# Transposing the image columns of the attention probabilities on TensorE instead of by DMA

**Profile.** The page is one execution under the profiler, slowest core; times in us unless marked ns, Lnnn a source line. Parts: engine busy times, 40 slices in busy tenths (PEclk is TensorE's granted clock), DMA queues, the critical chain, the costliest instruction groups (busy, mean ns, idle before and its releaser), DMA issues. The chain is left out here.

```text
span 768.9 us, 21760 instructions
## 1 busy us (share of the span) xinstructions
PE 644.1 (84%) x7947; PEld 522.4 (68%) x7947; DVE 555.7 (72%) x1612; ACT 551.6 (72%) x1347; POOL 504.3 (66%) x612
## 2 busy tenths in 40 slices
PE   2599297799999999998999989765419999999994
PEld 2599264588888788877788778654306777776774
DVE  6885356578999999997999979885445665555651
ACT  0977156699999888887899879763237777676770
POOL 7846513477778888988889887877541454454455
PEclk9799789899999999999999999997559999999998
DMA  8964539999989999998999888976126577766333
GB/s 287 235 171 94 166 66 156 148 162 174 157 160 166 164 174 163 180 169 154 166 159 188 173 151 150 172 125 121 45 55 154 122 160 156 155 117 107 57 35 36
DMA packets 286970, 110.55 MB, mean 144 GB/s; under 512 B 242350, under 2 KB 282011, under 8 KB 286608
## 3 DMA queue, kind: packets, MB, share of 16 engines
q1 hardware_dynamic: 275600, 98.42, 68.1%
q0 software_dynamic: 11264, 10.74, 8.4%
HBM read 34.29 MB, written 24.15 MB: 76 GB/s over the span
## 5 line engine op out<-in xcount | busy, mean ns | idle before, releaser
L1873 POOL DMA_INDIRECT out<-y,tok x56 | 89.3, 1594 | 106.2 <-DVE y L1846 105.3
L1531 POOL TENSOR_TENSOR pp<-p,pp 128x384 f16<-128x384 f32 x144 | 129.7, 915 | 29.5 <-ACT pp L1381 27.1
L1854 DVE TENSOR_TENSOR h<-g,h 128x432 f16<-128x432 f32 x96 | 58.4, 608 | 84.8 <-ACT h L1815 84.4
L692 PE MATMUL pj<-xt,wqkvh 128*128 128x256 f16 x648 | 110.3, 281 | 6.8 <-DVE qk L912 5.3
L912 DVE SCALAR_TENSOR_TENSOR qk<-pj,qk 128x512 f16<-128x512 f32 x108 | 73.6, 682 | 23.0 <-ACT qk L1346 23.0
L1580 POOL DMA_INDIRECT xg_d<-rows,sli x64 | 65.2, 1018 | 34.3 <-DVE sli L1196 19.4
L692 PE MATMUL pj<-xt,wqkvl 128*128 128x256 f16 x432 | 85.1, 280 | 0.0
L1381 ACT ACTIVATE pp<-p 128x384 f16<-128x384 f32 x144 | 73.9, 540 | 10.0 <-DMA pt<-pp 9.8
L1363 ACT ACTIVATE p<-sps,nm 128x144 f32<-128x144 f32 (+1 forms) x216 | 66.8, 397 | 17.6 <-POOL pp L1531 17.3
L1346 ACT ACTIVATE qk<-pj 128x512 f16<-128x512 f32 x108 | 68.2, 631 | 15.3 <-PE pj L692 14.6
L1363 ACT ACTIVATE p<-ptp,nm 128x144 f32<-128x144 f32 (+1 forms) x216 | 68.1, 423 | 12.8 <-DVE nm L883 11.6
(11 more groups left out here) (245 smaller groups left out, 2094.2 us busy)
## 6 DMA issues: line engine op xcount, KB each, us to landing
stage<-in_L_ffn_w SPq DMA_DIRECT2D x16, 384.0 KB, 5.8
xg_d<-zbuf SPq DMA_DIRECT2D x8, 588.0 KB, 6.6
stage<-in_L_ffn_w SPq DMA_DIRECT2D x8, 576.0 KB, 5.0
vi<-vimg_d SPq DMA_DIRECT2D x96, 32.5 KB
stage<-in_L_ffn_w SPq DMA_DIRECT2D x16, 192.0 KB, 5.7
hin<-in_txt SPq DMA_DIRECT2D x16, 192.0 KB
hres<-in_txt SPq DMA_DIRECT2D x16, 192.0 KB, 4.2
out<-h SPq DMA_DIRECT2D x16, 192.0 KB
```

The lines of the kernel that those rows point to most:

```text
L692: mm = pe.matmul(bank[:, t * 256:(t + 1) * 256], (wqkvh, wqkvl)[w][:, b, c:c + P], xt[:, q, e, :], start=i == 0, stop=i == 4)
L1531: g.tensor_tensor(pl[:, u % NPB, :, :], p32[:, u % 2, :, IT:SEQ], ph[:, u % NPB, :, :], ALU.subtract).then_inc(S["pll"], 1)
L1854: v.tensor_tensor(h16[:, par, 1, m, c], g32[:, q % 2, :], h16[:, par, 0, m, c], ALU.subtract).then_inc(S["hld"], 1)
L1873: g.indirect_dma_start(out, bass.IndirectOffsetOnAxis(ap=tok[0:n, 1 - par, u, :], axis=0), y2[0:n, 1 - par, u, :], None, compute_op=ALU.ad ...
```

**Timings so far.**

| | us |
|---|---|
| median of 3 runs | 773.08 |
| profiled execution | 770.93 |
| its span | 768.9 |
| TensorE busy | 644.1 (84%) |
| VectorE busy | 555.7 (72%) |
| ScalarE busy | 551.6 (72%) |
| GpSimd busy | 504.3 (66%) |

**Task.**

```
h = tok(x)                               # 32 x 16 x 192
h = concatenate([h, txt], axis=1)        # 32 x 144 x 192
a = layernorm(h)
Q, K, V = a @ W_Q, a @ W_K, a @ W_V      # 12 heads of 64
soft = softmax((Q @ K.T + causal) / sqrt(64))
h = h + (soft @ V) @ W_O
h = h + moe(layernorm(h))                # 8 experts, top 2, capacity 1.5
```

**Modification.** The seventh block of a unit leaves `pp`/`pt` and the DMA transpose. It lies in a tile of its own (`pq`); TensorE transposes it into the free end of the unit's score bank, from float16 column 864 on, and VectorE copies it to `pti`, from which P times V reads it. The score bank is given to the next scores only after this copy. The orders of all engines within a step are new, those of the last step too.

```diff
-        pp = sb("pp", [P, NPB, 7, P], F16, att)
+        pp = sb("pp", [P, NPB, 6, P], F16, att)
+        pq = sb("pq", [P, NPB, P], F16, att)
         ph, pl = pp[:, :, 0:3, :], pp[:, :, 3:6, :]
-        pi = pp[:, :, 6, 0:6 * IT].rearrange("p n (r t c) -> p n t r c", r=3, t=2)
-        pt = sb("pt", [P, NPB, 7, P], F16, att)
+        pi = pq[:, :, 0:6 * IT].rearrange("p n (r t c) -> p n t r c", r=3, t=2)
+        pt = sb("pt", [P, NPB, 6, P], F16, att)
+        pti = sb("pti", [P, NPB, P], F16, att)
...
+        sbanh = [b[:, :].bitcast(F16) for b in sps] + ptp
+        IC = 2 * 3 * SEQ
...
                 wait(pe, "exd", 8 * p + 2 * d - 2)
+                if isb(p):
+                    wait(pe, "pie", 8 * (p - 2) + 2 * d - 2)
...
+            def turn_i(off, u):
+                p = s - off
+                if not live(p) or not isb(p):
+                    return
+                wait(pe, "pli", 8 * (p - 2) + u + 1)
+                wait(pe, "pie", 8 * (p - 2) + u + 1 - 4)
+                pe.transpose(sbanh[u % 4][:, IC:IC + P], pq[:, u % NPB, :], ident[:, :]).then_inc(S["pit"], 1)
...
                 if isb(p):
+                    wait(pe, "pie", 8 * (p - 2) + u + 1)
                     for w in range(2):
-                        pe.matmul(ops[:, z:z + 195].rearrange("p (r d) -> p r d", r=3), pt[:, u % NPB, 6, :],
+                        pe.matmul(ops[:, z:z + 195].rearrange("p (r d) -> p r d", r=3), pti[:, u % NPB, :],
                                   vi[:, j, :, w, g, :], start=w == 0, stop=False)
...
+            def evac_i(off, u):
+                p = s - off
+                if not live(p) or not isb(p):
+                    return
+                wait(v, "pit", 8 * (p - 2) + u + 1)
+                wait(v, "pvd", 8 * p + u + 1 - NPB)
+                v.tensor_copy(pti[:, u % NPB, :], sbanh[u % 4][:, IC:IC + P]).then_inc(S["pie"], 1)
...
-                wait(a, f"ptt{u // 2 % 2}", 16 * (turns(p, u) - 1))
+                wait(a, "pit", 8 * (p - 2) + u + 1 - NPB)
                 a.activation(pi[:, u % NPB, 0, :, :], p32[:, u % 2, :, 0:IT], ACT.Copy).then_inc(S["phi"], 1)
...
                 wait(sp, "pll", 8 * p + 2 * v + 2)
-                if isb(p):
-                    wait(sp, "pli", 8 * (p - 2) + 2 * v + 2)
                 wait(sp, "pvd", 8 * p + 2 * v + 2 - NPB)
```

More of the change, by code:

```diff
@@ L834, in step_pe @@
             if s < TAIL:
-                pv(2, 3)
-                item(1, 7)
+                item(1, 8)
+                turn_i(2, 7)
+                merge(3, 0)
+                item(1, 9)
+                merge(3, 1)
+                transpose_x(0)
                 scores(1, 1)
-                item(1, 8)
-                merge(3, 1)
                 pv(2, 4)
-                item(1, 9)
-                transpose_x(0)
+                turn_i(1, 0)
+                turn_i(1, 1)
                 pv(2, 5)
-                scores(1, 2)
@@ L845, in step_pe @@
                 item(0, 0)
                 item(0, 1)
+                scores(1, 2)
+                turn_i(1, 2)
+                item(0, 2)
                 pv(2, 6)
                 pv(2, 7)
-                item(0, 2)
+                item(0, 3)
+                turn_i(1, 3)
                 count(4)
+                item(0, 4)
                 scores(1, 3)
-                item(0, 3)
-                item(0, 4)
-                transpose_r(3)
-                pv(1, 0)
-                pv(1, 1)
@@ L857, in step_pe @@
-                item(0, 5)
+                pv(1, 0)
+                item(0, 5)
+                turn_i(1, 4)
+                turn_i(1, 5)
+                pv(1, 1)
+                transpose_r(3)
+                item(0, 6)
+                scores(0, 0)
+                item(0, 7)
+                pv(1, 2)
+                pv(1, 3)
                 router(3)
[L859 to L862, removed]
-            else:
[L864 to L871, removed]
@@ new lines, in step_pe @@
+                turn_i(1, 6)
+            else:
+                item(1, 8); turn_i(2, 7); merge(3, 0); turn_i(1, 0); scores(1, 1); item(1, 9); pv(2, 4); pv(2, 5)
+                turn_i(1, 1); transpose_x(0); scores(1, 2); merge(3, 1); item(0, 0); turn_i(1, 2); pv(2, 6)
+                item(0, 1); turn_i(1, 3); pv(2, 7); item(0, 2); scores(1, 3); pv(1, 0); turn_i(1, 4); item(0, 3)
+                count(4); pv(1, 1); turn_i(1, 5); item(0, 4); transpose_r(3); scores(0, 0); pv(1, 2); pv(1, 3)
+                router(3); turn_i(1, 6); item(0, 5); pv(1, 4); pv(1, 5); turn_i(1, 7); merge(2, 0); scores(0, 1)
+                turn_i(0, 0); turn_i(0, 1); merge(2, 1); pv(1, 6); pv(1, 7); turn_i(0, 2); item(0, 6); item(0, 7)
+                scores(0, 2); pv(0, 0); turn_i(0, 3); scores(0, 3); pv(0, 1); count(3); turn_i(0, 4); item(0, 8)
+                item(0, 9); turn_i(0, 5); pv(0, 2); transpose_r(2); pv(0, 3); router(2); merge(1, 0); turn_i(0, 6)
+                merge(1, 1); turn_i(0, 7); pv(0, 4); pv(0, 5); count(2); pv(0, 6); pv(0, 7); transpose_r(1); router(1)
+                merge(0, 0); merge(0, 1); count(1); transpose_r(0); router(0); count(0)
@@ L1235, in step_dve @@
             if s < TAIL:
+                norm(2, 1)
+                top(4)
+                next_ids(5)
+                low(1, 7)
+                shift(4)
                 top_at(4)
-                rowmax(1, 0)
                 rowmax(1, 1)
-                low(1, 6)
-                place_img(5, 0)
-                chosen(4)
-                keep_k(1)
-                low(1, 7)
-                one_hot(4)
-                inv(2, 1)
-                place_img(5, 1)
-                norm(2, 1)
@@ L1266, in step_dve @@
-                norm_h(3)
-                low(0, 0)
-                rowmax(1, 4)
+                place_img(6, 4)
+                evac_i(2, 6)
+                place_img(5, 1)
+                evac_i(2, 7)
+                total(4)
+                low(1, 8)
+                stats(-1)
+                place_img(5, 2)
+                place_img(6, 5)
+                chosen(4)
+                low(1, 9)
+                residual(3)
+                place_img(6, 6)
+                inv_total(4)
@@ new lines, in step_dve @@
+                rowmax(1, 2)
+                stats2(3)
+                rowmax(1, 3)
+                aggr2(3)
+                shares(4)
+                aggr(-1)
+                var_h(3)
+                evac_i(1, 0)
+                evac_i(1, 1)
+                inv(2, 2)
+                var_x(-1)
+                low(0, 0)
+                norm(2, 2)
+                start_at(4)
+                norm_h(3)
+                one_hot(4)
+                low(0, 1)
+                place_img(5, 3)
@@ L1269, in step_dve @@
+                rowmax(1, 4)
+                evac_i(1, 2)
+                both(4)
+                marks(4)
+                low(0, 2)
+                rowmax(1, 5)
                 inv(2, 3)
-                var_x(-1)
+                evac_i(1, 3)
                 norm(2, 3)
[L1272 to L1275, removed]
+                low(0, 3)
                 counted(4)
-                both(4)
+                inv_both(4)
@@ L1278, in step_dve @@
                 pick(4)
-                low(0, 3)
-                inv_both(4)
                 rowmax(1, 6)
                 slot(4)
+                place_img(4, 0)
+                low(0, 4)
+                evac_i(1, 4)
+                evac_i(1, 5)
+                rowmax(1, 7)
+                inv(1, 0)
+                low(0, 5)
                 fill(4)
                 address(4)
-                place_img(5, 3)
-                rowmax(1, 7)
-                inv(1, 0)
+                norm(1, 0)
@@ L1288, in step_dve @@
                 send_to(4)
-                next_ids(4)
-                logits(3)
[L1291 to L1298, removed]
-            else:
[L1300 to L1320, removed]
@@ new lines, in step_dve @@
+                keep_k(0)
+                norm_x(-1)
+                low(0, 6)
+                rowmax(0, 0)
+                inv(1, 1)
+                logits(3)
+            else:
+                rowmax(1, 1); low(1, 7); top(4); top_at(4); shift(4); evac_i(2, 6); evac_i(2, 7); norm(2, 1)
+                low(1, 8); rowmax(1, 2); rowmax(1, 3); evac_i(1, 0); inv(2, 2); evac_i(1, 1); chosen(4); low(1, 9)
+                norm(2, 2); total(4); residual(3); stats2(3); rowmax(1, 4); rowmax(1, 5); low(0, 0); inv_total(4)
+                shares(4); next_ids(5); evac_i(1, 2); inv(2, 3); start_at(4); evac_i(1, 3); norm(2, 3); aggr2(3)
+                var_h(3); low(0, 1); one_hot(4); rowmax(1, 6); rowmax(1, 7); low(0, 2); evac_i(1, 4); both(4)
+                norm_h(3); inv(1, 0); evac_i(1, 5); norm(1, 0); counted(4); low(0, 3); pick(4); rowmax(0, 0)
+                start_at(3); slot(4); inv(1, 1); address(4); place_img(4, 0); logits(3); norm(1, 1); low(0, 4)
```

(140 more changed lines are left out.)

49 lines of the change are left out of this document (5 added, 44 removed).

**Effect.** New time over old: 1.0075, so slower.

The changed kernel takes 778.77 us (median of 4 runs, 777.24 to 779.59), the kernel before took 772.63 us beside it. The ratio is 1.0075, with a 95% interval of 1.0049 to 1.0101: 6.1 us slower by the medians, 5.8 by the ratio.

The account below looks back on a forecast made before the run. VectorE, left without slack, was taken to bound the block-pair steps: 1.0 us for copies less 0.5 for shorter transfers, over 13 to 16 steps 6 to 8 us, less a little for new orders: 779 us, range 765 to 792.

Parts of the forecast that it names:

- The pace-setter, VectorE: In the block-pair steps, VectorE would need 22.9 us of 23.0, in another step 23.8, leaving no idle time.
- Eight copies on a VectorE without slack: Per block-pair step, eight copies take 1.6 us of VectorE's time and lengthen the step by 1.0 us.
- Eight transposes on TensorE: Per block-pair step, eight added transposes cost about 0.7 us of TensorE, which then needs 22.6 us.
- The shorter transfer: Per block-pair step, one of seven blocks fewer by DMA cuts TensorE's waits, at most 1.1 us, and gives 0.5 back.
- The new orders save a little: At the steps that place image rows and in the drain, the new orders may save a little; no size given.
- The strongest other way: DMA engines pace the steps, copies fill VectorE's idle time, a step falls to about 22.5 us: 766 us; faster 0.28.

Follow-up runs that it names:

- the two kernels with a constant image block: The changed kernel without the copies, P times V reading a constant block for the image columns: 775.39 us with the transposes kept, 772.37 us without them.

**Why the prediction was right in the time and wrong in the reason.**

The forecast was 779 us and slower; 778.77 us was measured, 6.1 us above the kernel before. The pace-setter, VectorE, was named rightly, but the step that says what fills it was wrong. A step of the loop was forecast to grow by 0.5 us and grew by 1.06 us (10.6 us in ten steps); the end of attention gave back 4.5 us (3.7 in its last two steps, 0.8 from there to the last router result), where "a little" was forecast. So the number came out partly by compensation, which is luck.

**The cause.** The new orders cost the time. With them and the old transfer of seven blocks, no transposes on TensorE and no copies, the kernel took 780.8 us against 771.5 (7.9 us more by the ratio), and a step 23.66 us against 22.84: 8.2 of the 10.6 us that the ten steps grew by. A kernel with the new orders, six blocks and neither transposes nor copies had steps as long (23.64 us); that it took only 772.4 us in all comes from the start of attention and from its drain. VectorE paces these steps: in seven kernels (all but the one with the mechanism in the old orders) its idle time per ten steps stayed between 15.1 and 18.6 us while step length and busy time moved together (busy 210.8, length 228.4 in the kernel before; 218.7 and 236.6 with the new orders alone; 223.7 and 239.0 after the change). Where one operation of two elements was moved in the kernel before, VectorE's busy time rose by 6.8 us and the ten steps by 6.7. And the new orders fill VectorE not with work but with waiting inside its instructions: small operations on SBUF now stand where GpSimd runs one tensor operation behind the other, and end only behind them. An update of two elements per partition took 1263 ns instead of 156. Moved back alone it brought the changed kernel from 778.8 to 773.5 us (3.7 us by the ratios to the kernel before); moved alone in the kernel before, to where GpSimd was busy, it took that from 770.9 to 775.5 us. The other lengthened operations look alike: with this one there are 33 that can be told one by one in ten steps of the changed kernel, and of these 28 ended within 0.08 us behind a GpSimd operation and the other five within 0.13. What stays argued only is how much each of them (the normalisation `xn` and the one-hot `oh` longer, the small operations `ve` and `ix` shorter) adds to a step.

**Eight copies on a VectorE without slack cost 1.0 us a step.** A copy was forecast at 0.28 us and took 0.20 to 0.22. Of VectorE's time it was forecast to take 0.2 us, 1.6 us a step, as operations overlap; by the timeline it was about 0.8 us a step. The effect was smaller still: with the copies and the waits on them taken out of the changed kernel, the step fell from 23.90 to 23.73 us, 0.17 us, and the kernel by 3.4 us (1.9 by the ratios). The forecast took VectorE's other work as fixed. It isn't: VectorE's busy time rose by 4.8 us in ten steps for copies that sum to 15.2 us. About 7.6 us of that is overlap with the operations beside them, and the rest of the gap is that other operations were held up less, above all the slot numbers (`sl`), 848 to 150 ns. This term was several times too large per step, and in its place stands the 0.8 us of the orders.

**Eight transposes on TensorE, about 0.7 us a step.** With the transposes added alone, TensorE's busy time rose by 4.1 us in ten steps (220.85 to 224.96), 0.4 us a step, and the step by 0.09 us. The transposes were taken too dear by 0.3 us a step. TensorE was busy 96% of the ten steps before, yet 0.4 us more of its work moved the step by no more than two profiled executions can tell apart.

**The shorter transfer gives 0.5 us a step back.** Wrong. In the new orders, seven blocks or six made no difference to a steady step: 23.66 and 23.64 us. The forecast had taken TensorE's idle time by "issue" (14.2 us in 300) for waits for transfers, though the row named a DMA for 0.6 us only. The idle time before the image part of P times V, put down to "issue", stayed as it was (9.8 and 10.1 us) though this block no longer comes by DMA, so it had not been a wait for the transfer that was made shorter. That before the output projection fell from 7.7 to 2.7 us, but with the new orders and seven blocks it was 2.9 already: the orders did that. Outside the steady steps the six blocks did bring something: in the drain, from the eighteenth transpose to the last router result, 73.2 us with seven blocks became 68.7 in the changed kernel. Why there, was not tested. The relief was not tried in the old orders, where the DMA engines were busier.

**The new orders save a little.** This is the step that failed: the forecast had the orders save a little where image rows are placed and in the drain, and put them at nothing in all other steps, without a reason. They cost 0.8 us a step there. What it said of the two places did show in the trace: the long steps that place image rows went from 25.5 and 25.9 to 24.4 and 24.9 us while the others grew, and the last two steps fell from 52.0 to 48.3 us.

**The strongest other way** was that the DMA engines pace the steps and relief brings a step to 22.5 us. The DMA share fell from 0.94 to 0.78 and the step grew from 22.84 to 23.90 us; in the new orders 0.86 or 0.77 made no difference to a step. With one tiny VectorE operation moved in the kernel before, the step grew to 23.51 us while the share fell to 0.89. So nothing here shows that the DMA engines held the steps at their length.

The rule behind the cause is one of the Trainium skill: the page "SBUF — State Buffer", section "Who interferes with whom", says that VectorE and GpSimd share a pair of SBUF ports which one instruction holds for its whole length, and that `tensor_scalar`, copies and casts in a two-port mode and operations with two SBUF inputs contend for it, while `tensor_reduce` does not. The trace agrees: the `tensor_scalar` on two elements ended 0.04 us behind the second GpSimd operation, and in the same step a `tensor_reduce` on SBUF (322.83 to 322.98) took its usual 0.15 us inside a GpSimd operation (322.51 to 323.43). By that rule the hold-up could have been a rival in the forecast, but its sign could not be read from the orders without the times at which GpSimd works.

**What to carry to other kernels.**

Where GpSimd is busy 85% of the time beside VectorE, the place of a VectorE operation on SBUF is part of its price: look in the groups for tiny operations whose mean is near a microsecond, and put them where GpSimd waits for VectorE. When a change comes with new orders, run the orders with the old mechanism first; here that one run separated the two, and a sum of added instructions could not. And a full engine's busy time may hold waiting and overlap, so that added work can cost far less than the sum of its lengths: here 1.5 us of copies a step made the step 0.2 us longer.

**What the runs showed that was not expected.**

A `tensor_scalar` on 128x2 elements took 156 ns, 1263 ns or 1870 ns depending only on its place. That can be more than the rest of the GpSimd operation in which it starts: in the changed kernel it started at 319.77, and a second GpSimd operation (of 0.92 us) that started 0.40 us later still got in ahead of it. Relieving one such operation handed a part of the hold-up to the next (`dl` from 192 to 722 ns).

In the three steps ahead of the ten, from the third transpose to the sixth, the two kernels with a constant image block took 64.4 and 64.8 us in their profiled executions. The others took 66.5 to 69.8 us (84.1 with the mechanism in the old orders). Part of it is one wait of TensorE for a DMA transpose, 3.2 us in the changed kernel and 3.3 us in the one with its orders and seven blocks, which the two kernels with a constant block do not have; why they do not have it stays open.
